# One normalising product between the rotary products, weights converted last, cross energies in the first units

### What is the reference?

```python
x = _layernorm(x + _L0_attn_ref(x, L0_attn_w_qkv, L0_attn_w_o), axis=-1)
x = _layernorm(x + _L0_xattn_ref(x, ctx_1024, Wq, bq, Wk, bk), axis=-1)
x = _layernorm(x + _L0_ffn_ref(x, weight, gate_w, A_w, B_w), axis=-1)

# attention: 16 heads of 128, rotary positions, causal window of 64 keys
q_r = q * cos + _rotate_half(q) * sin
k_r = k * cos + _rotate_half(k) * sin
scores = jnp.einsum('bhnd,bhkd->bhnk', q, k) * scale
att = jax.nn.softmax(jnp.where(valid[None, None], scores, -jnp.inf), axis=-1)
y = jnp.einsum('bni,di->bnd', einsum('bhnk,bhkd->bhnd', att, v), w_o)

# cross: energies of the context with itself, softmax, mixes x's features
query = jnp.einsum('bnc,dc->bnd', teacher_features, Wq) + bq
key = jnp.einsum('bnc,dc->bnd', teacher_features, Wk) + bk
attention = jax.nn.softmax(jnp.einsum('bnd,bmd->bnm', query, key), axis=-1)
x_m = jnp.einsum('bln,bmn->blm', teacher_logits, attention)

# ffn: a dense layer plus top-2 of 8 low-rank experts
```

### Which lines change?

Four changes are made together. The four tensor_scalar products that normalise a unit's probabilities become one tensor_tensor with a broadcast reciprocal, and it stands between q's and k's rotary products instead of ahead of both; the work "between" now comes ahead of it too. The rotary tables are held once and broadcast over the two batches. ScalarE converts the weights of later units at the end of a period instead of its beginning. In the prologue the loads are reordered, all four context projections come ahead of unit 1's, x's second half is loaded into another buffer and split in period 5 (before: 2), k's products of unit 1 follow the first mask, and the cross-attention's energies move from periods 5, 7, 9, 11 to 0 to 3, with their later steps two periods earlier.

```diff
-            load_v(0)
             sp.dma_start(mask[:, :], score_mask).then_inc(mask_in, 16)
             sp.dma_start(ident_pad[:, :], identity).then_inc(mask_in, 16)
+            load_v(0)
             load_qk(2)
-            sp.dma_start(x_second, x_T[:, :, PAIR:2 * PAIR]).then_inc(xT2_in, 16)
             load_qk(3)
             load_o(0)
-            sp.dma_start(ffn_w[:, :, :], ffn_T).then_inc(ffn_in, 16)
...
+            load_v(1)
             load_qk(4)
-            load_v(1)
-            sp.wait_ge(xproj_ready, 4)
-            sp.dma_start(acc[:, :, :], x_nat).then_inc(nat_in, 16)
+            sp.dma_start(x_second, x_T[:, :, PAIR:2 * PAIR]).then_inc(xT2_in, 16)
...
 (TensorE)
                 wait(pe, head_done, p - 1)
-                if p in (5, 7, 9, 11):
-                    cross_energy((p - 5) // 2)
-                if p in (8, 10, 12, 14):
-                    cross_transposes((p - 8) // 2)
+                if p < BATCH:
+                    cross_energy(p)
+                if p in (6, 8, 10, 12):
+                    cross_transposes((p - 6) // 2)
...
             first_projections()
-            cross_project(0)
-            cross_project(1)
+            for n in range(4):
+                cross_project(n)
             q_project(1)
             k_project(1)
-            cross_project(2)
-            cross_project(3)
...
 (VectorE)
-                dve.tensor_tensor(rope[:, n, :], src[:, :], cosT[:, :], ALU.mult)
+                dve.tensor_tensor(both(rope[:, n, :]), both(src[:, :]), table(cosT[:, :]), ALU.mult)
...
-                for b in range(2):
-                    for c in range(2):
-                        part = probs[:, u % 2, b, c * S0:(c + 1) * S0]
-                        last = dve.tensor_scalar(part, part, rinv[:, 2 * b + c:2 * b + c + 1], None, ALU.mult)
-                last.then_inc(probs_done, 1)
+                blocks = probs[:, u % 2, :, :].rearrange("p b (c n) -> p (b c) n", c=2)
+                dve.tensor_tensor(blocks, blocks, rinv[:, :].unsqueeze(2).to_broadcast([P, 4, S0]),
+                                  ALU.mult).then_inc(probs_done, 1)
...
-            k_scale(1)
             dve.wait_ge(mask_in, 32)
             for p in range(UNITS):
                 mask_and_max(p)
+                if p == 0:
+                    k_scale(1)
                 if p >= 2:
                     head_low(p - 2)
-                normalise(p)
                 between(p)
                 if p + 2 < UNITS:
                     q_scale(p + 2)
+                normalise(p)
+                if p + 2 < UNITS:
                     k_scale(p + 2)
...
 (ScalarE)
             for p in range(UNITS):
                 if p >= 2:
                     head_high(p - 2)
                 first_in(p)
+                exps(p)
+                copy_values(p)
+                between(p)
+                if p >= 1:
+                    copy_probs(p - 1)
                 if p + 3 < UNITS:
                     weight_high(p + 3)
                 if p % 2 and (p - 1) // 2 < GROUPS:
                     o_high((p - 1) // 2)
                 if p % 2 == 0 and p // 2 + 1 < GROUPS:
                     v_high(p // 2 + 1)
-                exps(p)
-                copy_values(p)
-                if p == 2:
+                if p == 5:
                     act.wait_ge(xT2_in, 16)
                     act.activation(x_hi[:, :, PAIR:2 * PAIR], x_second, ACT.Copy).then_inc(x2hi_done, 1)
-                between(p)
-                if p >= 1:
-                    copy_probs(p - 1)
                 last_in(p)
```

More of the change, by code:

```diff
@@ L77, in build @@
         xk_sb = sb("xk", [P, TOK])
-        cosT = sb("cosT", [P, PAIR])
-        sinT = sb("sinT", [P, PAIR])
+        cosT = sb("cosT", [P, SEQ])
+        sinT = sb("sinT", [P, SEQ])
         mask = sb("mask", [P, SW])
@@ L111, in build @@
         x_first = rope[:, 0:2, :]
-        x_second = energy[:, 0:2, :, :].rearrange("p a b n -> p a (b n)")
+        x_second = acc[:, TOK // DM:, :].rearrange("p (a b) n -> p a (b n)", a=KT)
         ctx_sb = acc[:, 0:TOK // DM, :].rearrange("p a n -> p (a n)")
@@ L238, in _ @@
             load_qk(1)
-            load_v(0)
             sp.dma_start(mask[:, :], score_mask).then_inc(mask_in, 16)
             sp.dma_start(ident_pad[:, :], identity).then_inc(mask_in, 16)
+            load_v(0)
             load_qk(2)
-            sp.dma_start(x_second, x_T[:, :, PAIR:2 * PAIR]).then_inc(xT2_in, 16)
             load_qk(3)
             load_o(0)
-            sp.dma_start(ffn_w[:, :, :], ffn_T).then_inc(ffn_in, 16)
-            sp.dma_start(lora_b[:, :], lora_bT).then_inc(ffn_in, 16)
-            sp.dma_start(tri[:, :], below).then_inc(ffn_in, 16)
+            load_v(1)
             load_qk(4)
-            load_v(1)
-            sp.wait_ge(xproj_ready, 4)
-            sp.dma_start(acc[:, :, :], x_nat).then_inc(nat_in, 16)
+            sp.dma_start(x_second, x_T[:, :, PAIR:2 * PAIR]).then_inc(xT2_in, 16)
             for p in range(1, UNITS - 4):
@@ L258, in _ @@
                     load_o(p // 2)
+                if p == 6:
+                    sp.dma_start(ffn_w[:, :, :], ffn_T).then_inc(ffn_in, 16)
+                    sp.dma_start(lora_b[:, :], lora_bT).then_inc(ffn_in, 16)
+                    sp.dma_start(tri[:, :], below).then_inc(ffn_in, 16)
+                if p == 8:
+                    sp.wait_ge(xproj_ready, 4)
+                    sp.wait_ge(x2lo_done, 1)
+                    sp.dma_start(acc[:, :, :], x_nat).then_inc(nat_in, 16)
             for part, done, count in ((B0, x3_done_act, 2), (B1, x3_done_act, 4), (T4, x3_done_act, 5),
@@ L508, in bank_o_free @@
             def bank_o_free(p):
[L510 to L513, removed]
+                if p < BATCH:
+                    pe.wait_ge(energy_copied, p + 1)
+                if p in (6, 8, 10, 12):
+                    pe.wait_ge(mix_copied, (p - 6) // 2 + 1)
                 if p == 20:
@@ L552, in _ @@
                 between(p)
-                if p == 1:
-                    pe.wait_ge(xproj_copied, 4)
                 if p >= 1:
@@ L610, in rotate, with both, table @@
                 h = HD // 2
-                dve.tensor_tensor(rope[:, n, :], src[:, :], cosT[:, :], ALU.mult)
-                dve.tensor_tensor(rope[0:h, n + 1, :], src[h:HD, :], sinT[h:HD, :], ALU.mult)
-                return dve.tensor_tensor(rope[h:HD, n + 1, :], src[0:h, :], sinT[0:h, :], ALU.mult)
+                def both(rows):
+                    return rows.rearrange("p (b n) -> p b n", b=2)
+                def table(rows):
+                    return rows.unsqueeze(1).to_broadcast([rows.shape[0], 2, SEQ])
+                dve.tensor_tensor(both(rope[:, n, :]), both(src[:, :]), table(cosT[:, :]), ALU.mult)
+                dve.tensor_tensor(both(rope[0:h, n + 1, :]), both(src[h:HD, :]), table(sinT[h:HD, :]), ALU.mult)
+                return dve.tensor_tensor(both(rope[h:HD, n + 1, :]), both(src[0:h, :]), table(sinT[0:h, :]), ALU.mult)
             def q_scale(u):
@@ L771, in between @@
                 nonlocal ranked_b0, ranked_b1
[L772 to L775, removed]
+                if p in (4, 6, 8, 10):
+                    cross_max((p - 4) // 2)
+                if p in (5, 7, 9, 11):
+                    cross_normalise((p - 5) // 2)
                 if p == 18:
@@ L907, in copy_energy @@
                 act.wait_ge(energy_ready, b + 1)
-                if b == 0:
-                    act.wait_ge(x2lo_done, 1)
                 act.activation(energy[:, b, :, :].rearrange("p m n -> p (m n)"), bank_o[:, :],
@@ L984, in between @@
             def between(p):
[L985 to L988, removed]
+                if p < BATCH:
+                    copy_energy(p)
+                if p in (6, 8, 10, 12):
+                    copy_mix((p - 6) // 2)
                 if p == 20:
@@ L1014, in last_in @@
             def last_in(p):
-                if p in (6, 8, 10, 12):
-                    cross_exps((p - 6) // 2)
+                if p in (4, 6, 8, 10):
+                    cross_exps((p - 4) // 2)
                 if p == 26:
@@ L1024, in _ @@
             weight_high(0)
-            weight_high(1)
             add_bias(0)
             add_bias(1)
+            weight_high(1)
+            add_bias(2)
+            add_bias(3)
             v_high(0)
             weight_high(2)
-            add_bias(2)
-            add_bias(3)
             for p in range(UNITS):
@@ L1152, in _ @@
             v_low(0)
+            rotate_q(1)
             weight_low(2)
-            rotate_q(1)
             pool.wait_ge(zeroed, 1)
@@ L1221 @@
     lay |= {
-        "rope_cos": np.tile(np.concatenate([cos, cos]), (1, 2)),
-        "rope_sin": np.tile(np.concatenate([sin, -sin]), (1, 2)),
+        "rope_cos": np.concatenate([cos, cos]),
+        "rope_sin": np.concatenate([sin, -sin]),
         "score_mask": np.where(seen, f32(0), f32(-1e30)),
```

### What does the profiler show before the change?

The page is one execution under the profiler, slowest core; times in us unless marked ns, Lnnn a source line. Parts: engine busy times, 40 slices in busy tenths (PEclk is TensorE's granted clock), DMA queues, the critical chain, the costliest instruction groups (busy, mean ns, idle before and its releaser), DMA issues.

```text
span 345.5 us, 6424 instructions
## 1 busy us (share of the span) xinstructions
PE 315.5 (91%) x2112; PEld 276.4 (80%) x2112; DVE 269.8 (78%) x852; ACT 173.3 (50%) x545; POOL 164.2 (48%) x169
## 2 busy tenths in 40 slices
PE   2996859999999999989999999999999999887793
PEld 1575758989888888879999989999899999777571
DVE  3748888888888888888888887787688886632684
ACT  2363644555574655646444465565355554553141
POOL 1575665555554555545544456464254441401424
PEclk9999898999999999999999999999999999999899
DMA  6961211121222120011011101010111000000001
GB/s 234 308 207 66 62 35 63 61 64 61 64 62 63 61 64 30 22 41 35 31 42 42 37 26 33 8 32 30 32 31 33 1 2 1 2 30 31 2 0 62
DMA packets 9809, 18.22 MB, mean 53 GB/s; under 512 B 1200, under 2 KB 2224, under 8 KB 9648
## 3 DMA queue, kind: packets, MB, share of 16 engines
q1 hardware_dynamic: 9776, 17.81, 16.0%
HBM read 16.75 MB, written 1.05 MB: 52 GB/s over the span
## 4 chain that ended last, share of the span: by engine, by line
PE 52%; DVE 22%; issue 11%; ACT 9%; POOL 3%; DMA 2%; SPq 0%; POOLq 0%; DVEq 0%; ACTq 0%
PE bank_v L270 8%; PE bank_y L270 8%; PE bank_q L270 8%; PE bank_k L270 7%; ACT probs L889 6%; DVE rope L611 5%; DVE probs L640 5%; DVE rope L613 4%; PE bank_o L362 4%; PE bank_s L339 3%; PE bank_o L364 2%; PE bank_s L333 2%; DVE rope L612 2%; DMA rope<-x_T_dram 1%; PE bank_t L350 1%
## 5 line engine op out<-in xcount | busy, mean ns | idle before, releaser
L1095 POOL TENSOR_TENSOR qr<-rope 128x512 f32<-128x512 f32 x32 | 41.0, 1282 | 101.9 <-DVE rope L613 101.9
L889 ACT ACTIVATE probs<-masked,nmin 128x128 f32<-128x128 f32 x128 | 49.9, 391 | 44.5 <-issue 36.3
L879 ACT ACTIVATE head_hi<-bank_o 128x512 fp32r<-128x512 f32 x32 | 19.1, 597 | 73.5 <-PE bank_o L364 73.5
L1095 POOL TENSOR_TENSOR kr<-rope 128x512 f32<-128x512 f32 x32 | 41.5, 1296 | 26.1 <-DVE rope L613 26.1
L640 DVE TENSOR_SCALAR probs<-probs,rinv 128x128 f32<-128x128 f32 x128 | 46.3, 423 | 1.1
L1079 POOL TENSOR_TENSOR qk_lo<-stage,qk_hi 128x512 fp32r<-128x512 f32 x32 | 41.1, 1283 | 9.3 <-ACT qk_hi L853 9.3
L270 PE MATMUL bank_v<-v_hi,x_hi 128*128 128x256 f32 x128 | 39.4, 308 | 0.2 <-ACT vals L897 0.2
L270 PE MATMUL bank_y<-o_hi,head_hi 128*128 128x256 f32 x128 | 36.5, 285 | 2.2 <-DVE head_lo L645 2.2
L270 PE MATMUL bank_v<-v_hi,x_lo 128*128 128x256 f32 x128 | 36.3, 284 | 0.0
L270 PE MATMUL bank_y<-o_lo,head_hi 128*128 128x256 f32 x128 | 36.2, 283 | 0.0
L270 PE MATMUL bank_y<-o_hi,head_lo 128*128 128x256 f32 x128 | 36.2, 283 | 0.0
(11 more groups left out here) (178 smaller groups left out, 909.7 us busy)
## 6 DMA issues: line engine op xcount, KB each, us to landing
stage<-w_qk_dram SPq DMA_DIRECT2D x32, 256.0 KB, 2.9
stage<-w_v_dram SPq DMA_DIRECT2D x8, 256.0 KB, 3.0
stage<-w_o_dram SPq DMA_DIRECT2D x8, 256.0 KB, 3.0
acc<-x_nat_dram SPq DMA_DIRECT2D x1, 1024.0 KB, 8.0
rope<-x_T_dram SPq DMA_DIRECT2D x2, 256.0 KB, 4.2
acc<-ctx_T_dram SPq DMA_DIRECT2D x1, 512.0 KB, 6.0
energy<-x_T_dram SPq DMA_DIRECT2D x1, 512.0 KB, 6.3
out_dram<-acc SPq DMA_DIRECT2D x2, 256.0 KB, 2.5
```

What stands on the lines that cost most here:

```text
L879: act.activation(head_hi[:, u % 4, :], bank_o[:, :], ACT.Copy).then_inc(head_hi_done, 1)
L889: last = act.activation(probs[:, u % 2, b, o], masked[:, b, o], ACT.Exp, bias=nmin[:, b, c:c + 1], scale=-1.0, accum_out=rsum[:, 2 * b + c ...
L1095: pool.tensor_tensor(dst[:, u % 2, :], rope[:, n, :], rope[:, n + 1, :], ALU.add).then_inc(rotated, 1)
```

### How fast was the old version?

| | |
|---|---|
| median of 3 runs | 347.81 us (347.65 to 348.18) |
| the profiled execution | 347.41 us, span 345.5 us |
| PE busy | 315.5 us, 91% |
| DVE busy | 269.8 us, 78% |
| ACT busy | 173.3 us, 50% |
| POOL busy | 164.2 us, 48% |
| chain that ended last | PE 52%, DVE 22%, issue 11%, ACT 9% |
| PE idle before `bank_t` L350, released by `head_lo` | 4.7 us, 3 times, longest 3.6 |
| `probs<-probs,rinv` L640, x128 | 46.3 us, mean 423 ns |
| granted clock, 34.6 to 43.2 us and 51.8 to 60.5 us | 0.83 and 0.84 of full speed |

### What was expected?

The prediction took VectorE's serial chain to bound the first half and TensorE the second; about -5.5 us (units 0 to 5), -4 (units 5 to 17) and +3 (second half) made -6.5 in all, so 341.3 us, range 336 to 346.

### What happened to the run time?

Run time went up by 5.1%.

The changed kernel takes 366.0 us (363.95 to 367.28, 4 runs) against 347.95 us (4 runs); the ratio is 1.0514, with a 95% interval of 1.0455 to 1.0572. It is 18 us slower. The profiled execution took 367.28 us, with a span of 365.2 us.

The account below looks back on a forecast made before the run.

Parts of the forecast that it names:

- the ring: New loop from q's products through normalise and head_lo to the next q products: 8.7 us a unit, 0.3 above TensorE's 8.39.
- the price of the product: The one 128x512 normalising product was priced at 0.69 us, as head_lo, plus 0.2 us for the reciprocal.
- a warning: First half: the four normalising products take about 2.0 us while GpSimd works beside them; quiet second half: 0.87 us.
- the first units: Units 0 to 5: short normalise, energies moved, k's second products behind the first mask; about -5.5 us.
- From scores(5) to scores(17): Units 5 to 17: from 9.17 to 8.7 us each, plus four groups of transposes (0.44 each); about -4 us.
- From scores(17) to scores(31): Second half: the new loop costs up to 0.3 us for each of 14 units; +3 us.
- the first two terms: Units 0 to 5, about -5.5 us, and units 5 to 17, about -4 us.
- The strongest way to the other side: New loop at 9.1 us in every unit: 0.7 us for each of the last 14, first half's gain lost; 349.5 us.

### Why was the prediction wrong?

**The main cause.** The kernel became 18 us slower because normalising moved from behind head_lo to between q's and k's rotary products (head_lo is the low part of a head's output, which VectorE makes). There it lies on a ring that closes once in each unit: q's rotary products, reciprocal, normalise, k's rotary products, mask, head_lo, TensorE's transposes (behind the wait for head_lo), TensorE's q projection. With the product alone put back, and all else of the change kept, the kernel took 335.1 us, 31 us less than the changed kernel's 366.0 and 13 less than the 347.9 before. Some 17 to 19 of the 31 us are, by an estimate, waits of the product for GpSimd (the 32 products took 40.9 us in the changed kernel, 24.0 with the product put back, and would take 22.1 undisturbed); most of the rest is the ring itself. With the place alone changed in the old kernel it took 380.9 us, 33 more than before. With TensorE's wait for head_lo left out where no work needs it, the same order took 353.2 us, and the freed units from 13 to 19 fell back to 8.4 us.

**Right: the ring.** The prediction saw that a ring closes and added it up from the old trace: 8.7 us for a unit with a product of 0.69 us, against TensorE's 8.39. When GpSimd's addition was held back so that the product did take 0.69 us, the units without other work of TensorE were 8.75 us.

**Wrong: the price of the product.** This is the step that failed. The product was priced at 0.69 us, like head_lo, which has one operand in PSUM. The product has its tensor in SBUF and its broadcast reciprocal there too, and GpSimd's instructions read SBUF. In the changed kernel it took 1.28 us on average. The prediction added only 0.3 us a unit for the ring. The traces of the kernels with the product in the new place and TensorE's wait kept fit one sum: a unit in which TensorE has no other work (units 14 to 18), from one start of q's rotary products to the next, is 8.06 us plus the duration of the product or of the four products.

| kernel | product or products, us | unit, us |
|---|---|---|
| changed, GpSimd's addition held back | 0.69 | 8.75 |
| changed | 0.93 | 8.99 |
| changed | 1.66 | 9.72 |
| before, place alone changed | 1.77 | 9.83 |

Each of these is over TensorE's 8.39 us, so whatever the product takes longer there, the unit takes longer. The new place has a bad neighbour: the end of q's rotary products, which lets VectorE go on to normalise, also releases GpSimd's addition. In the second half GpSimd's started at 188.25 us, the product at 188.41, and the product ended 0.55 us after GpSimd was done. In the first half the product, at 1.32 to 1.38 us, waits for the low part of new weights of v or of the output, which stands ahead of the addition. Holding the addition back gave 11 us (355.1 us).

The old trace held a warning, though not the answer. The prediction had noted that the four products took 2.0 us beside GpSimd and 0.87 alone, took it for a feature of the four products, and didn't ask what GpSimd would be doing in the new place. In the old trace GpSimd's addition already starts 0.08 us after the end of q's rotary products (183.47 against 182.71 + 0.68 us).

The Trainium skill, page "SBUF — State Buffer", section "Who interferes with whom", states that a VectorE instruction with two SBUF inputs, or one in a 2-port mode, and a GpSimd instruction that reads SBUF share an exclusive resource: whichever issues first keeps it for the whole instruction. The trace agrees, in both directions: the product behind GpSimd's addition took 1.66 us instead of 0.69, and v_lo (the low part of a weight of v) on GpSimd, started 0.04 us behind the one product in the old place, took 1.80 us instead of 1.29. The rotary products, with one operand in PSUM, kept 0.68 to 0.69 us in every unit of the changed kernel, beside GpSimd too, which also agrees. One thing in the traces the order of the recorded starts doesn't explain: in the old kernel the first of the four small products started 0.05 us ahead of v_lo and still took 1.42 us, as if it had come second.

**Also wrong: the first units.** The price of the product isn't the whole miss. In the changed kernel the 32 products took 40.9 us, 18.8 more than at 0.69 each. Taken off in full, that leaves an estimated 347.2 us, about the time before and still not the predicted 341.3. The prediction took 5.5 us off for units 0 to 5 and let the ring begin only behind them; 0.7 us was measured. The ring closes there too: before the cross-attention's energies of period 3, at 48.08 us, TensorE had stood idle for 1.94 us, waiting for head_lo. After that, from 49.5 to 52.7 us, the granted clock was 0.51 of full speed, the lower level of 1.2 GHz, and q's projection took 2.58 us of the chain instead of 1.39. With the product put back the clock stayed at 1.00 from 34.6 to 60.5 us. The kernel before had two such stretches (0.50 from 34.4 to 37.5 us, 0.52 from 51.5 to 54.8), and the prediction counted the clock on neither side. How much of the gain of the faster kernels in these units is the clock and how much the order was not taken apart.

**The sum, term by term.** scores(n) is the start of unit n on TensorE. Up to scores(5), -5.5 us was predicted and -0.7 measured. From scores(5) to scores(17), -4 against +4.9: the ring at 1.3 us of product comes to 9.4 us, no shorter than VectorE's old chain. From scores(17) to scores(31), +3 against +15.5; with GpSimd's addition held back it was +5.7, so a ring with a product of 0.69 us costs more than the +3 as well. The gains of the first two terms exist, but only in the old place: with the product put back the three stretches came to -4.6, -7.6 and -0.2 us against the kernel before.

**Where that gain lies.** The one product in the old place, in an otherwise unchanged kernel, took 337.7 us, so most of the 13 us come from it and about 3 from the energies, the prologue and the weights together; these weren't taken apart further. The gain is larger than the difference in work (0.87 against 0.69 us undisturbed), because in the old kernel's first half the four took about 2.0 us, where the one product in the same place takes 0.69. The traces show where the 2.0 us come from: the first of the four waits for GpSimd's low part of new weights (1.42 us at 61.01) and the other three take 0.27 to 0.28 each. The one product starts just as closely ahead of GpSimd and isn't held up; GpSimd's instruction is. Why the small product loses this start and the large one wins it stays open.

**The strongest way to the other side** in the prediction was this ring at 9.1 us in every unit and 349.5 us in total, and a slower kernel had a chance of 6%. It named the mechanism, but its price of 1.7 us is a tenth of the 18 measured. Its terms don't add up either: 0.7 us for each of 14 units is 9.8, and with the 5.5 us off for the first units and nothing gained in units 5 to 17 that makes 352 us, not 349.5. The rest is size: by the sum above, the ring was 9.4 us in the first half and up to 9.7 in the second, before any other work of TensorE that lies on it.

### What carries over to other kernels?

An engine's idle time is free only if what fills it doesn't stand between two steps that another engine closes into a ring; so before moving an instruction into a gap, follow the loop from the gap's releaser back to itself, and add the instruction to it. Then look at what the same releaser sets free on GpSimd: an instruction of VectorE with both inputs in SBUF that starts together with one of GpSimd's may have to wait for its end. And when a ring is only some 0.3 us above the bottleneck, its uncertain term decides the sign; price that term at its longest occurrence in the trace too.

### What did the runs show of the hardware that was not expected?

One broadcast product of 128x512 in float32, SBUF to SBUF, took 0.69 us alone and 1.66 us when it started 0.16 us behind a GpSimd addition of 1.27 us. Four products of 128x128 took 0.87 us alone, 1.77 us beside one GpSimd instruction and 4.64 us beside three back to back, where three of the four were held up. The loss goes either way: GpSimd's 1.29 us became 1.80 when it started 0.04 us behind VectorE's product. Starts this close don't tell who loses: a 128x128 tensor_scalar that started 0.05 us ahead of GpSimd's 1.29 us instruction took 1.42 us instead of 0.27 to 0.28, while the 128x512 tensor_tensor in the same place kept its 0.69 us in all 32 units.
